# AdaLN block: PE transposes of q and k, a casting DMA for the fp16 probabilities, and straight code for all batches

**Trace summary.** One profiled execution on the slowest core, in us unless ns is written; L12 is line 12 of the kernel. 1 busy time (PEld: TensorE's weight loads), 2 busy tenths in 40 slices (PEclk: granted clock), 3 DMA queues, 4 the chain that ended last, 5 costly groups with the idle time before them and its releaser, 6 DMA issues. The chain is left out here.

```text
span 1298.6 us, 27518 instructions
## 1 busy us (share of the span) xinstructions
PE 989.4 (76%) x9638; PEld 686.0 (53%) x9638; DVE 920.0 (71%) x2029; ACT 767.2 (59%) x1140; POOL 1026.3 (79%) x774
## 2 busy tenths in 40 slices
PE   2456676888887887878868787868888788878867
PEld 2235454556655565555645565555655566545544
DVE  4756666688768876678766877488776877687646
ACT  1357766666657665576656666476565766575611
POOL 2588999899889998799787999789988998984200
PEclk9998988889988998989889899899998899989989
DMA  4023331222232221322122322222213222222000
GB/s 181 16 58 69 56 56 36 55 50 43 49 66 49 42 50 27 74 42 50 41 43 50 50 50 46 61 51 42 50 27 65 42 50 50 59 49 42 1 17 8
DMA packets 154821, 63.75 MB, mean 49 GB/s; under 512 B 137280, under 2 KB 149568, under 8 KB 154560
## 3 DMA queue, kind: packets, MB, share of 16 engines
q1 hardware_dynamic: 154688, 61.98, 24.1%
HBM read 9.52 MB, written 2.10 MB: 9 GB/s over the span
## 5 line engine op out<-in xcount | busy, mean ns | idle before, releaser
L1073 DVE TENSOR_TENSOR pl<-pr,ph 128x2048 f16<-128x2048 f32 x128 | 341.4, 2667 | 11.4 <-POOL ph L460 11.4
L460 POOL TENSOR_SCALAR ph<-pr 128x2048 f16<-128x2048 f32 x128 | 245.3, 1916 | 102.6 <-ACT pr L511 102.5
L511 ACT ACTIVATE pr<-pr 128x1024 f32<-128x1024 f32 x256 | 262.8, 1056 | 0.0
L502 ACT ACTIVATE pr<-S 128x1024 f32<-128x1024 f32 x256 | 260.9, 1022 | 2.5 <-DVE pl L1073 2.0
L677 PE MATMUL O<-Vh,ph 128*128 128x65 f16 x2048 | 220.9, 202 | 8.5 <-DVE O_sb L1086 8.3
L660 PE MATMUL S<-QK 128*128 128x512 f16 x512 | 211.1, 412 | 12.0 <-issue 10.2
L678 PE MATMUL O<-Vl,ph 128*128 128x64 f16 x2048 | 219.8, 200 | 0.0
L679 PE MATMUL O<-Vh,pl 128*128 128x65 f16 x2048 | 219.5, 201 | 0.0
L661 PE MATMUL S<-QK,KS 128*128 128x512 f16 x512 | 207.6, 405 | 0.0
L677 PEld LDWEIGHTS O<-Vh,ph 128*128 128x128 f16 x2048 | 199.1, 103 | 13.5 <-DVE pl L1073 6.9
L678 PEld LDWEIGHTS O<-Vl,ph 128*128 128x128 f16 x2048 | 199.2, 103 | 4.6 <-issue 1.6
(11 more groups left out here) (201 smaller groups left out, 2029.5 us busy)
## 6 DMA issues: line engine op xcount, KB each, us to landing
KS<-QK SPq DMA_DIRECT2D x64, 256.0 KB, 3.6
x_in<-in_x SPq DMA_DIRECT2D x8, 256.0 KB, 3.1
QK<-qks SPq DMA_TRANSPOSE x128, 3.1
x<-in_x SPq DMA_DIRECT2D x8, 256.0 KB, 3.3
out<-hb SPq DMA_DIRECT2D x8, 256.0 KB, 2.7
pr<-in_wqkv SPq DMA_DIRECT2D x1, 1536.0 KB, 7.1
OT<-in_wg SPq DMA_DIRECT2D x1, 576.0 KB, 10.9
OT<-in_wu SPq DMA_DIRECT2D x1, 576.0 KB, 11.8
```

The costliest lines, as they stand in the source:

```text
L460: nc.gpsimd.tensor_scalar(ph[:, h % 2].rearrange("p a q -> p (a q)"), pr[:, h % 2].rearrange("p a q -> p (a q)"), 1.0, 0.0, ALU.mult, ALU. ...
L502: nc.scalar.activation(pr[:, k, 2 * u:2 * u + 2, :], S[u][:], ACT.Tanh, scale=QSCALE * QSCALE / SOFTCLAMP).then_inc(tanh_d, 1)
L511: nc.scalar.activation(half, half, ACT.Exp, scale=SOFTCLAMP * DH ** -0.5).then_inc(exp_d, 1)
L1073: V.tensor_tensor(pl[:, h % 2], pr[:, h % 2], ph[:, h % 2], ALU.subtract).then_inc(plo_rdy, 1)
```

**Old kernel.**

- time, median of 3 runs: 1301.73 us (1301.62 to 1305.87)
- profiled execution, its time: 1300.37 us
- profiled execution, its span: 1298.6 us
- mean granted PE clock: 0.919
- busy PE / DVE / ACT / GpSimd: 76% / 71% / 59% / 79% of the span
- share of the 16 DMA engines, queue of the transfers: 24.1%
- from 480 to 620 us (140 us): PE, DVE, ACT, GpSimd busy: 110.44, 102.10, 85.79, 121.40 us

**Task.**

```python
q = _head_rmsnorm(q, q_gamma)                 # (b, 16, 512, 64)
k = _head_rmsnorm(k, k_gamma)
sim = jnp.einsum('bhid,bhjd->bhij', q, k)
sim = jnp.tanh(sim / SOFTCLAMP) * SOFTCLAMP   # SOFTCLAMP = 50
sim = sim * DIM_HEAD ** (-0.5)
attn = jax.nn.softmax(sim, axis=-1)
out = jnp.einsum('bhij,bhjd->bhid', attn, v)
...
x = x + gb * _L0_ffn_ref(h, ...)              # 4 of 16 experts of width 64, plus a shared one
```

**Patch.** Three things. All batches are written out, with no loop. The fp16 copy `ph` of the probabilities is a casting DMA that GpSimd issues, with a semaphore for each parity. And q and k are transposed on PE: eight fp16 transposes of 128x128 a slot, five slots ahead, into the PSUM bank `M6` that the projections of q, k and v use too, and from there ScalarE copies them to `QK` (whose layout is changed), after the first gate and before the second half of the exponential. `VEC_STEPS` counts VectorE's steps of a loop body and no longer has a loop to count for.

```diff
-        QK = sb("QK", [P, 2, 2, GH, SEQ], F16)
+        QK = sb("QK", [P, 2, RING, SEQ], F16)
+        T16 = M6[:, :].bitcast(F16).rearrange("p (h t) -> p h t", t=P)
...
-            return (M6, ACC) if isinstance(b, int) and b < 0 else (M6, M6)
+            return (M7, ACC) if isinstance(b, int) and b < 0 else (M6, M6)
...
         def run(eng, slot, last_features=None, segment=None):
 
-            for b in (-1, 0, 1):
-                for h in range(HEADS):
-                    slot(b, h)
-            if segment:
-                segment(2)
-            with eng.Fori(2, NB - 2) as b:
-                for h in range(HEADS):
-                    slot(b, h)
-            if segment:
-                segment(NB - 2)
-            for b in (NB - 2, NB - 1):
+            for b in range(-1, NB):
                 for h in range(HEADS):
                     slot(b, h)
...
@@ sync: swap of the halves of k, and the transposes @@
-                        for i in range(2):
-                            hold(sp, t_dma[i], 16 * (PAIRS * b + (h + 6) // 2))
-                        sp.dma_start(KS[DH:P, hs, :], QK[0:DH, g % 2, 1]).then_inc(k_swap[g], 16)
-                        sp.dma_start(KS[0:DH, hs, :], QK[DH:P, g % 2, 1]).then_inc(k_swap[g], 16)
-                    if live(b, h, 6):
-
-                        g, t, s = (h + 6) % HEADS // GH, (h + 6) % NT, HEADS * b + h
-                        hold(sp, qlo_rdy, s + 7)
-                        if t == 0 and live(b, h, -2):
-                            hold(sp, s_ps, 2 * (s + 2))
-                        sp.dma_start_transpose(QK[:, g % 2, :, :, t * P:(t + 1) * P].rearrange("p r h t -> p (r h) t"),
-                                               qks[:, (h + 6) % 2].rearrange("p n a d -> p (n a d)")
-                                               ).then_inc(t_dma[(h + 6) % 2], 16)
+                        sp.wait_ge(t_ev, HEADS * b + h + 6)
+                        sp.dma_start(KS[DH:P, hs, :], QK[0:DH, 1, hs, :]).then_inc(k_swap[g], 16)
+                        sp.dma_start(KS[0:DH, hs, :], QK[DH:P, 1, hs, :]).then_inc(k_swap[g], 16)
...
@@ gpsimd @@
-                        nc.gpsimd.tensor_scalar(ph[:, h % 2].rearrange("p a q -> p (a q)"),
-                                                pr[:, h % 2].rearrange("p a q -> p (a q)"),
-                                                1.0, 0.0, ALU.mult, ALU.add).then_inc(phi_d, 1)
+                        pool.dma_start(ph[:, h % 2], pr[:, h % 2]).then_inc(phi_d[h % 2], 16)
...
-                            hold(pool, t_dma[(h + 7) % 2], 16 * (PAIRS * b + (h + 7) // 2))
+                            hold(pool, t_ps, s + 5 + 1)
...
@@ scalar, in slot @@
                     gate(b, tile, 0)
+                    if live(b, h, 5):
+
+                        g, t = (h + 5) % HEADS // GH, (h + 5) % NT
+                        act.wait_ge(t_ps, s + 5 + 1)
+                        nc.scalar.activation(QK[:, :, GH * (g % 2):GH * (g % 2) + GH, t * P:(t + 1) * P],
+                                             T16.rearrange("p (r h) t -> p r h t", r=2), ACT.Copy).then_inc(t_ev, 1)
                     exponential(b, h, 1)
...
@@ tensor @@
-                        mm(S[u][:, a, :], QK[:, r // GH, 1, r % GH, ks], QK[:, r // GH, 0, r % GH, :], start=True, stop=False)
-                        last = mm(S[u][:, a, :], KS[:, r, ks], QK[:, r // GH, 0, r % GH, :], start=False, stop=True)
+                        mm(S[u][:, a, :], QK[:, 1, r, ks], QK[:, 0, r, :], start=True, stop=False)
+                        last = mm(S[u][:, a, :], KS[:, r, ks], QK[:, 0, r, :], start=False, stop=True)
...
                     if ffn and h % 2:
                         gate_up(b, tile, 0)
+                    if live(b, h, 5):
+
+                        pe.wait_ge(qlo_rdy, s + 5 + 1)
+                        if live(b, h, 7) and not first(b, 0):
+                            pe.wait_ge(v_evac, s + 8)
+                        elif live(b, h, 4):
+                            pe.wait_ge(t_ev, s + 5)
+                        for n in range(2 * GH):
+                            last = nc.tensor.transpose(T16[:, n, :],
+                                                       qks[:, (h + 5) % 2, n].rearrange("p a d -> p (a d)"),
+                                                       ident16[:])
+                        last.then_inc(t_ps, 1)
                     if ffn and h % 2 == 0:
                         gate_up(b, tile, 0)
...
+                        elif live(b, h, 5):
+                            pe.wait_ge(t_ev, s + 5 + 1)
                         elif live(b, h, 7):
                             pe.wait_ge(v_evac, s + 8)
...
@@ vector @@
-                        dve.wait_ge(phi_d, s + 1)
+                        dve.wait_ge(phi_d[h % 2], 16 * (PAIRS * b + h // 2 + 1))
                         V.tensor_tensor(pl[:, h % 2], pr[:, h % 2], ph[:, h % 2], ALU.subtract).then_inc(plo_rdy, 1)
```

More of the change, by code:

```diff
@@ L62 @@
 FFN0 = 7
-VEC_STEPS = 142
+VEC_STEPS = 86
 MAGIC = 1597463007.0
@@ L313, in block_kernel @@
         qk_ps, v_ps = sem("qk_ps"), sem("v_ps")
+        t_ps = sem("t_ps")
         s_ps = sem("s_ps")
@@ L328, in block_kernel @@
         v_ev = sem("v_ev")
-        t_dma = [sem(f"t_dma{i}") for i in range(2)]
+        t_ev = sem("t_ev")
         tanh_d = sem("tanh_d")
@@ L344, in block_kernel @@
         qlo_rdy = sem("qlo_rdy")
-        phi_d = sem("phi_d")
+        phi_d = [sem(f"phi_d{i}") for i in range(2)]
         l_gu, l_cb = sem("l_gu"), sem("l_cb")
@@ L692, in slot @@
                         pe.wait_ge(xh_rdy, NT * (b + 2))
+                        if isinstance(b, int) and b == 0:
+                            pe.wait_ge(sqa_d, 12)
                         if live(b, h, -3):
@@ L723, in slot @@
                                 pe.wait_ge(sqa_d, s + 12)
+                        elif live(b, h, 5):
+                            pe.wait_ge(t_ev, s + 5 + 1)
                         elif live(b, h, 7):
                             pe.wait_ge(v_evac, s + 8)
-                        if isinstance(b, int) and s == 0:
-                            pe.wait_ge(sqa_d, s + 12)
                         elif live(b, h, 11):
@@ L749, in slot @@
                                 pe.wait_ge(sqa_d, s + 13)
-                        elif live(b, h, 7):
-                            pe.wait_ge(v_evac, s + 8)
+                        elif live(b, h, 5):
+                            pe.wait_ge(t_ev, s + 6)
                         mm3(proj_banks(b)[1][:, 0:GW], part(hV, slice(i * P, (i + 1) * P)),
```

**After the run.** Change in run time: +6.7%.

| | before | after |
|---|---|---|
| time, median | 1302.11 us (4 runs) | 1390.18 us (1385.7 to 1394.65, 4 runs) |
| ratio to before, 95% interval | | 1.0666 [1.0646, 1.0686] |
| span of the profiled execution | 1298.6 us | 1388.0 us |
| mean granted PE clock | 0.919 | 0.916 |

What follows compares the result with a forecast made beforehand. No single engine was full; a loop through ScalarE, the fp16 copy, VectorE and PE set the pace at 8.55 us a head. About +80 us on 72 heads and -10 us on 56 gave 1370 us, range 1265 to 1460.

Steps and rivals of the forecast that it cites:

- That GpSimd doesn't set the pace: GpSimd, busy 79% of the span, isn't the bound; taking 1.9 us a head off it gains nothing on the path.
- The strongest way to the other side: GpSimd paces the loop and the DMA lands in 4.5 us: about 1240 us; chance of a faster kernel 0.25.
- the loop that the prediction named: Exponential's second half on ScalarE, fp16 copy, VectorE's residual, next head's gating, PE, ScalarE again: 17.1 us per two heads.
- The DMA's latency: Casting DMA reading 1 MB: about 5.7 us plus 0.5 us for issue, 6.2 us, so 1.65 us later per two heads.
- the gap of 4.55 us: Time read in the kernel before from the exponential's end to the start of `pl`, which the DMA's 6.2 us replaces.
- my sum for the loop: Loop over two heads: 17.1 + 1.65 + 1.05 + 0.2 - 0.7 = 19.3 us, 9.65 us a head.
- That the eviction adds its time of 1.05 us a head pair to the same loop: ScalarE's 128x1024 eviction ahead of the exponential's second half adds 1.05 us to the loop over two heads.
- The term of 0.2 us for PE's eight transposes: PE's eight transposes take about 0.6 us, of which perhaps a third isn't hidden: 0.2 us per two heads.
- Where the loss lies: 72 heads with expert work lose 1.1 us each, about 80 us; the 56 others gain 10 us.
- Residual with less of GpSimd beside it: VectorE's `pl` may lose up to 0.7 us of its 3.27 us with less GpSimd work beside it.
- Straight code priced at nothing: Writing out all batches instead of looping neither gains nor costs time: 0 us.

**Why the prediction had the right size, and what in it was wrong.**

The forecast was 1370 us, slower, and 1390.18 us was measured. The main cause of the measured outcome is that the DMA's latency and the eviction ahead of the exponential use up the same room in front of VectorE's residual. Measured on straight code (1287 us), the casting DMA alone cost 2.6% of the kernel before (33 us), the PE transposes with their eviction alone 1.7% (21 us), and both together 7.8% (101 us). An idle ScalarE pass in place of the transposes and the eviction, together with the DMA, cost 3.0% (39 us) more than the sum of what each cost alone, so this surplus doesn't need the transposes. With the eviction moved behind the exponential, 3.6% (46 us) came back (1339.1 us), and VectorE's wait for the DMA fell from 112.2 to 25.8 us. Straight code gave 1.1% (14 us). Part of the 46 us may be PE's clock, which was 0.916 of full speed with the eviction ahead and 0.949 with it behind.

Step by step:

- **That GpSimd doesn't set the pace, and that taking 1.9 us a head from it is worth nothing: right.** GpSimd's busy time fell from 1026.3 to 758.2 us and no time was won. In the kernel before, VectorE had stood only 11.4 us in all for the pass. The strongest way to the other side was that GpSimd paced the loop and the DMA landed in 4.5 us. The DMA did, in 4.4 us (median), and with the copy by DMA and nothing else but straight code the kernel took 1320.14 us, more than the 1286.99 us with the pass. That the pace comes from just the loop that the prediction named, from exponential over copy and residual to the next gating, isn't shown.
- **The DMA's latency, put at 6.2 us: wrong, too large.** It landed 4.3 us (median) after its issue began, and the issue began 0.3 us after the exponential ended: about 4.6 us, hardly longer than the gap of 4.55 us that I had read. The mean over all heads, from the exponential's end to the landing, was 5.1 us, as some issues and landings came late. With 4.6 us my sum for the loop would have been 17.1 + 0.05 + 1.05 + 0.2 - 0.7 = 17.7 us for two heads, 0.3 us a head more than before, and the forecast about 1315 us. The Trainium skill, page "DMA: Bandwidth & Descriptors", section "Anatomy of one DMA — SWDGE (gpsimd) path" (a DMA issued from GpSimd), gives about 2.0 us plus the bytes over 436 GB/s; my estimate from it for 1 MB is 4.4 us and for the 512 KB written 3.2 us. The measured median of 4.3 us agrees with the bytes read; one size alone doesn't show more.
- **That the eviction adds its time of 1.05 us a head pair to the same loop: its time was right, its price was not.** It lasts 1.025 us. Alone it was mostly hidden (an idle ScalarE pass of that size in its place cost 15 us in the whole kernel, 0.1 us a head): about half of its 135.2 us went into a wait of ScalarE for PE, which fell from 132.7 to 61.8 us. Next to the DMA the same pass cost 4.2%, or 54 us (ratios 1.0148 and 1.0565 to the kernel before). I had taken each term as a length of one fixed chain, where each is hidden up to a slack. The slack was spent by one and then missing for the other. The term of 0.2 us for PE's eight transposes was small indeed: with the GpSimd pass kept, the transposes with their eviction took 6 us more in the whole kernel than the idle pass (1308.24 and 1301.83 us).
- **Where the loss lies: wrong.** I put 80 us, 1.1 us a head, on 72 heads with expert work and a gain of 10 us on the 56 others. Only 63 heads run beside expert work, as that of the last batch comes behind its attention. In batches 1 to 6 the nine intervals of the heads with expert work got longer by 5.1 us a batch (0.57 us a head), the seven others by 3.7 us (0.53), and batch 0, without expert work, lost 18.8 us. The slack for the DMA was where I had said there was none. With the DMA alone the nine intervals stayed (83.7 and 83.1 us), while the seven others went from 63.7 to 66.6 us and batch 0, where a head had taken 6.6 to 10.5 us, got 16 us longer.
- **Residual with less of GpSimd beside it: right in sign, smaller.** The mean `pl` went from 2667 to 2432 ns, 0.24 us, against up to 0.7 us forecast. A `pl` that starts while a GpSimd pass is under way takes longer (below).
- **Straight code priced at nothing: wrong.** It gave 14 us, at the three seams between the loop's rounds, where the interval between two residuals was 10.8 to 11.7 us with the loop and 6.45 us without.

So the forecast's time came out near by luck in part: a latency that was too long, charged on too few heads (1.1 us on 72 heads, where 0.5 to 0.6 us on nearly all was measured), stood in for two costs that are dear only together. What stays open is why batch 0 loses most. DMAs in each other's way seem to explain little of it. With the casting DMA beside the DMA transposes, the 16 DMA engines were busy for 59% of batch 0 (31% with the pass) and the casting DMA took up to 7.7 us to land. In the whole change, where the DMA transposes are gone, they were busy for 36% of it, the casting DMA took up to 7.0 us, and batch 0 was no shorter (143.3 and 146.4 us).

**What to carry to other kernels.**

Before a pass on an engine is replaced by a DMA, measure the room from the producer's end to the point where the consumer would start anyway, at many places of the timeline, and treat it as one budget: at the head looked at here it was 4.56 us, the DMA used 4.47, and an eviction that moved the producer 0.92 us later then left VectorE standing for 0.75 us. Costs of two edits that draw on one slack don't add: here 33 and 21 us became 101. On an in-order engine, try to put other work behind the instruction that starts a long latency; the same eviction, moved by one place, was worth 46 us, although PE's wait for it rose from 35.9 to 91.0 us.

**What the runs showed of the hardware.**

A GpSimd pass that starts while VectorE's `pl` runs stands still until `pl` is done. The kernel before with only its loop written out shows it. There `pl` ran from 771.29 to 773.58 us; the first pass starts inside that time, the squares behind it (`sq`, of as many elements) start after it (timeline of GpSimd):

```profile
771.51 3.08 POOL L478 TENSOR_TENSOR qks<-qk,qks 128x512 f16<-128x512 f32 x1
774.56 1.03 POOL L439 TENSOR_TENSOR sq<-qk 128x512 f32<-128x512 f32 x1
```

The kernel after, while no `pl` runs, has this for the same operation as the first:

```profile
835.01 1.16 POOL L468 TENSOR_TENSOR qks<-qk,qks 128x512 f16<-128x512 f32 x1
```

So the 3.08 us are the 1.16 us of the pass plus some 1.9 us in which it stood. The Trainium skill has the rule in "SBUF — State Buffer", section "SBUF: two separate sides": a VectorE operation with two inputs in SBUF and a GpSimd operation that reads SBUF share a port pair, and the one that comes second blocks until the first is done. The trace agrees: all 16 passes of this kind that start inside a `pl` there end 1.0 us after it. It agrees the other way round too. In the kernel before, this pass began 0.04 us ahead of a `pl` at 610.05 us, and that `pl` took 3.27 us, against 2.28 us where no pass was under way:

```profile
610.01 1.17 POOL L488 TENSOR_TENSOR qks<-qk,qks 128x512 f16<-128x512 f32 x1
```

That means that part of GpSimd's 79% was waiting that the profile counts as busy, so its busy share overstates its load.

The other thing that I had not expected is the seam of a hardware loop: 4.4 to 5.3 us lost at each of three seams, measured between two `pl` with the loop and without it, in a kernel whose engines run each other's work many slots ahead.
